# Order of routing, zero fill and row maps around a mixture-of-experts kernel's first dense chunk

### Which function is being tuned?

```python
def ffn(x):                      # _L0_ffn_ref; _L1_ffn_ref has relu in place of swiglu
    gate = x @ gate_w
    w, sel = top_k(gate, 2); w = softmax(w)
    h = swiglu(einsum('ecd,td->tec', W1, x) + b1)
    y = einsum('edf,tef->ted', W2, h) + b2
    return (take_along_axis(y, sel) * w).sum()

x = x + 0.5 * ffn0(layernorm(x)); x = x + attn0(layernorm(x)); x = x + 0.5 * ffn0(layernorm(x))
x = x + 0.5 * ffn1(layernorm(x)); x = x + attn1(layernorm(x)); x = x + 0.5 * ffn1(layernorm(x))
```

### What was edited?

In D0, each routing step of the sorted chunks gets another place between the steps j, on TensorE, ScalarE and VectorE: the first chunk's choice and placing move up, most steps of the second and third move down. The routine that makes the maps and the gather rows is cut in two: `map_steps` keeps its place beside the dense chunk or the attention, `posg_steps` (14 steps, about 17 VectorE instructions) moves beside the blocks of each sorted pass. On SyncE's queue the first zero fill goes ahead of the loads of the last four experts' weights.

```diff
@@ -468,20 +468,20 @@
                 pe_T(e, p1)
             elif j == 1:
                 pe_logits(e, p1)
-            elif j == 2:
+            elif j == 3:
                 e.wait_ge(R["lg"], p1.q + 1)
+                pe_rank_part(e, p1)
                 pe_T(e, p2)
-            elif j == 3:
-                pe_rank_part(e, p1)
+            elif j == 4:
                 pe_logits(e, p2)
-            elif j == 4:
+            elif j == 5:
                 e.wait_ge(R["lg"], p2.q + 1)
                 pe_T(e, p3)
-            elif j == 5:
                 e.wait_ge(M["off"], p1.nth)
                 pe_rank_part(e, p2)
+            elif j == 6:
                 pe_logits(e, p3)
-            elif j == 7:
+            elif j == 8:
                 e.wait_ge(M["off"], p2.nth)
                 pe_rank_part(e, p3)
             elif j == 10:
@@ -1103,13 +1103,13 @@
                 act_xn(e, p2)
             elif j == 2:
                 act_th(e, p1)
+            elif j == 3:
                 act_xnT(e, p2)
-            elif j == 3:
                 act_xn(e, p3)
-            elif j == 4:
+            elif j == 5:
                 act_th(e, p2)
                 act_xnT(e, p3)
-            elif j == 6:
+            elif j == 7:
                 act_th(e, p3)
             elif j == 10:
                 act_combT(e, D0)
@@ -1595,7 +1595,7 @@
 
         NEAR = 12582912.0
 
-        def place_end_steps(e, g):
+        def map_steps(e, g):
 
             done = g.place0 + 3 * PLACE_PART
             place = M["place"]
@@ -1678,6 +1678,14 @@
             yield
             e.wait_ge(place, done + 23)
             e.tensor_scalar(rmap[g.p][:, :], bsum[:, :], float(P), None, ALU.mult).then_inc(M["map"], 1)
+
+        def posg_steps(e, g):
+
+            done = g.place0 + 3 * PLACE_PART
+            place = M["place"]
+            first = offs[:, 0:E]
+            b8, s8 = bigs[:, 0:E], sbase[:, 0:E]
+            e.wait_ge(M["map"], 2 * g.i + 2)
             e.scalar_tensor_tensor(out=delta[:, 0:E], in0=base[:, 0:E], scalar=-float(BS), in1=first, op0=ALU.mult,
                                    op1=ALU.add).then_inc(place, 1)
             yield
@@ -1845,7 +1853,7 @@
             for _ in range(n):
                 next(steps, None)
 
-        def dve_beside_d0(e, j, ends0):
+        def dve_beside_d0(e, j, choice1, map0):
             p1, p2, p3 = S0.parts
             if j == 0:
                 dve_top2(e, D0.m)
@@ -1853,26 +1861,28 @@
             elif j == 1:
                 dve_choice(e, D0.m)
                 dve_top2(e, p1)
+                some(choice1, 3)
                 dve_stats(e, p3)
             elif j == 2:
-                dve_choice(e, p1)
+                dve_place_part(e, p1)
             elif j == 3:
-                dve_place_part(e, p1)
-                dve_top2(e, p2)
+                some(choice1, PLACES)
             elif j == 4:
                 dve_comb(e, D0)
+                dve_top2(e, p2)
+            elif j == 5:
                 dve_choice(e, p2)
-            elif j == 5:
+            elif j == 6:
                 dve_place_part(e, p2)
                 dve_top2(e, p3)
-            elif j == 6:
+            elif j == 7:
                 dve_choice(e, p3)
-            elif j == 7:
+            elif j == 8:
                 dve_place_part(e, p3)
             elif j == 12:
                 dve_b2(e, D0)
-            if j >= 8:
-                some(ends0, 4 if j < 14 else 6)
+            if j >= 9:
+                some(map0, 4)
 
 
         TK = 2 * (2 * ROUNDS - 1)
@@ -1945,10 +1955,11 @@
             q = slice(a % 2 * 2 * S, (a % 2 + 1) * 2 * S)
             e.tensor_tensor(pS[:, q], msk[:, :], eS[:, q], ALU.mult).then_inc(A["p"], 1)
 
-        def dve_beside_s0(e, n):
+        def dve_beside_s0(e, n, posg0):
             if n == 0:
                 dve_a0_norm(e, 0)
                 dve_late(e)
+            some(posg0, 4)
             for i in range(searched(n), searched(n + 1)):
                 dve_a0_topk(e, i // TK, i % TK, i % TK + 1)
             if n == NBLK - 3:
@@ -1957,7 +1968,7 @@
 
         COMBINE_A0 = {5 + 2 * t: t for t in range(GT)}
 
-        def a0_steps(e, a, ends1):
+        def a0_steps(e, a, map1):
 
             b, r = a // 8, a % 8
             if b > 0 and r == 3:
@@ -1976,11 +1987,9 @@
             if a - 1 in RANK_A0:
                 yield from place_part_steps(e, S1.parts[RANK_A0[a - 1]])
             elif a - 2 in RANK_A0 and RANK_A0[a - 2] == 2:
-                yield from itertools.islice(ends1, 12)
+                yield from itertools.islice(map1, 12)
             elif a - 3 in RANK_A0 and RANK_A0[a - 3] == 2:
-                yield from itertools.islice(ends1, 13)
-            elif a - 4 in RANK_A0 and RANK_A0[a - 4] == 2:
-                yield from ends1
+                yield from map1
 
             if 2 <= b <= 6 and r == 0:
                 dve_a0_x(e, b - 2)
@@ -1995,9 +2004,9 @@
                 yield from a0_norm_steps(e, b + 1)
 
         def dve_a0(e):
-            ends1 = place_end_steps(e, S1)
+            map1 = map_steps(e, S1)
             for a in range(8 * B):
-                beside = a0_steps(e, a, ends1)
+                beside = a0_steps(e, a, map1)
                 if a >= LEAD:
 
                     for i in range(TK):
@@ -2164,7 +2173,8 @@
 
                 dve_stats(e, S3.parts[2])
 
-        def dve_beside_s1(e, n):
+        def dve_beside_s1(e, n, posg1):
+            some(posg1, 2)
             if n == 2:
                 dve_a0_x(e, B - 1)
                 dve_stats(e, D1.m)
@@ -2196,7 +2206,7 @@
             elif j == 15:
                 dve_stats(e, p2)
 
-        def dve_beside_d2(e, j, ends2):
+        def dve_beside_d2(e, j, map2):
             p1, p2, p3 = S2.parts
             if j == 0:
                 dve_stats(e, p3)
@@ -2218,9 +2228,11 @@
             elif j == 12:
                 dve_b2(e, D2)
             if j >= 9:
-                some(ends2, 4 if j < 14 else 6)
-
-        def dve_beside_s2(e, n):
+                some(map2, 5)
+
+        def dve_beside_s2(e, n, posg2):
+            if n >= 11:
+                some(posg2, 3)
             if 1 <= n < FB + 3:
                 dve_a1_key(e, n - 1)
             if n == 1:
@@ -2230,7 +2242,9 @@
             elif n >= NBLK - 4 and n < NBLK - 1:
                 dve_a1_step(e, n - NBLK)
 
-        def dve_beside_s3(e, n):
+        def dve_beside_s3(e, n, posg3):
+            if n >= 3:
+                some(posg3, 2)
             if n == 0:
                 dve_a1_tail(e, NC - 1)
             elif n == 1:
@@ -2258,22 +2272,26 @@
             dve_stats(e, D0.m)
             dve_xn(e, D0.m)
             dve_stats(e, S0.parts[0])
-            ends0 = place_end_steps(e, S0)
-            dve_dense(e, D0, lambda e, j: dve_beside_d0(e, j, ends0))
-            dve_blocks(e, S0, dve_beside_s0)
+            map0 = map_steps(e, S0)
+            choice1 = choice_steps(e, S0.parts[0])
+            dve_dense(e, D0, lambda e, j: dve_beside_d0(e, j, choice1, map0))
+            posg0 = posg_steps(e, S0)
+            dve_blocks(e, S0, lambda e, n: dve_beside_s0(e, n, posg0))
             dve_a0(e)
-            dve_blocks(e, S1, dve_beside_s1)
+            posg1 = posg_steps(e, S1)
+            dve_blocks(e, S1, lambda e, n: dve_beside_s1(e, n, posg1))
             dve_dense(e, D1, dve_beside_d1)
-            ends2 = place_end_steps(e, S2)
-            dve_dense(e, D2, lambda e, j: dve_beside_d2(e, j, ends2))
-            some(ends2, PLACES)
-            dve_blocks(e, S2, dve_beside_s2)
-            ends = place_end_steps(e, S3)
+            map2 = map_steps(e, S2)
+            dve_dense(e, D2, lambda e, j: dve_beside_d2(e, j, map2))
+            posg2 = posg_steps(e, S2)
+            dve_blocks(e, S2, lambda e, n: dve_beside_s2(e, n, posg2))
+            ends = map_steps(e, S3)
             for p in range(-1, PAIRS):
                 dve_a1_step(e, p, ends)
             for _ in ends:
                 pass
-            dve_blocks(e, S3, dve_beside_s3)
+            posg3 = posg_steps(e, S3)
+            dve_blocks(e, S3, lambda e, n: dve_beside_s3(e, n, posg3))
             dve_dense(e, D3, dve_beside_d3)
 
 
@@ -2517,8 +2535,7 @@
             load_x(0, 0, CT)
             load_first(0)
             load_x(1, CT, NT)
-            for n in range(1, 4):
-                load_first(n)
+            load_first(1)
             e.wait_ge(s_zero, 1)
             areas = xsc[0:E * CAP, :].rearrange("(e c p r) d -> c p e (r d)", e=E, c=PARTS, p=P)
 
@@ -2526,6 +2543,8 @@
 
                 e.dma_start(areas[c], qn[:, 0:CN].unsqueeze(1).to_broadcast([P, E, CN])).then_inc(s_fill[c], 16)
             fill(0)
+            for n in range(2, 4):
+                load_first(n)
 
             t0 = tab["m0"].rearrange("(e p) c -> p e c", p=P)
             for n in range(4):
```

### Where does the old version spend its time?

One profiled execution on the slowest core, in us unless ns is written; L12 is line 12 of the kernel. 1 busy time (PEld: TensorE's weight loads), 2 busy tenths in 40 slices (PEclk: granted clock), 3 DMA queues, 4 the chain that ended last, 5 costly groups with the idle time before them and its releaser, 6 DMA issues.

```text
span 1076.5 us, 17822 instructions
## 1 busy us (share of the span) xinstructions
PE 948.5 (88%) x4996; PEld 719.4 (67%) x4996; DVE 783.2 (73%) x3201; ACT 565.6 (53%) x1329; POOL 458.1 (43%) x538
## 2 busy tenths in 40 slices
PE   5779988999999998867997888989899989988993
PEld 3457866777787776756984566856566756656962
DVE  5584799999999999995565764448578776856324
ACT  3335664555554554523763443877567657642631
POOL 1620049998658867853005552013502040141043
PEclk9898975555555555555998998999899999998997
DMA  9826613000420000005683214530100000004842
GB/s 309 288 86 216 197 53 140 13 13 13 81 19 13 8 1 9 13 27 169 186 276 84 75 42 151 171 103 21 35 1 2 1 20 2 1 30 147 261 137 64
DMA packets 65184, 93.67 MB, mean 87 GB/s; under 512 B 12336, under 2 KB 43200, under 8 KB 64960
## 3 DMA queue, kind: packets, MB, share of 16 engines
q1 hardware_dynamic: 47424, 71.55, 22.0%
q0 software_dynamic: 6144, 12.60, 3.9%
q10 hardware_dynamic: 11520, 8.39, 2.4%
HBM read 69.94 MB, written 28.86 MB: 92 GB/s over the span
## 4 chain that ended last, share of the span: by engine, by line
PE 51%; DVE 9%; another core or an unknown queue 6%; issue 5%; POOL 5%; ACT 3%; DMA 0%; ACTq 0%; SPq 0%; POOLq 0%; DVEq 0%
PE bank L831 9%; PE bank L434 5%; PE bank L391 4%; PE bank L816 4%; PE bank L447 4%; PE bank L581 3%; PE bank L403 3%; PE bank L806 3%; PE bank L800 2%; PE bank L567 2%; PE bank L550 2%; POOL vb L1940 2%; DVE vb L1910 2%; DVE sg L1912 2%
## 5 line engine op out<-in xcount | busy, mean ns | idle before, releaser
L2320 POOL DMA_INDIRECT yg<-ys,posg x96 | 95.1, 991 | 136.7 <-issue 63.4
L1910 DVE MAX8 vb<-sg 128x8 f32<-128x256 f32 x384 | 142.1, 405 | 0.0
L1940 POOL TENSOR_SCALAR vb<-sS,vb 128x256 f32<-128x256 f32 x126 | 116.1, 933 | 54.8 <-DVE vb L1910 54.7
L2304 POOL DMA_INDIRECT xsc<-xnS,posu x96 | 95.8, 998 | 54.5 <-DVE posu L1590 29.5
L581 PEld LDWEIGHTS bank<-kn,qn 128*128 128x128 f32 x512 | 111.8, 320 | 1.5 <-ACT qn L1196 1.1
L391 PE MATMUL bank<-xnT,ws 128*128 128x512 f32 x192 | 102.9, 668 | 5.7 <-ACT vbM L1038 4.0
L581 PE MATMUL bank<-kn,qn 128*128 128x17 f32 x512 | 106.2, 348 | 1.0 <-ACT qn L1196 0.7
L1190 ACT ACTIVATE hb<-sS,negm 128x256 f32<-128x256 f32 x128 | 58.0, 503 | 91.7 <-POOL negm L2336 70.1
L1912 DVE MATCH_REPLACE8 sg<-vb,sg 128x256 f32<-128x256 f32 x256 | 101.8, 401 | 0.0
L434 PE MATMUL bank<-xbT,ws 128*128 128x256 f32 (+1 forms) x480 | 101.3, 349 | 0.5 <-DVE hbM L1761 0.5
L1946 POOL TENSOR_TENSOR hb<-vb,hb 128x512 f32<-128x512 f32 x63 | 80.2, 1273 | 36.1 <-ACT hb L1190 27.0
(11 more groups left out here) (245 smaller groups left out, 1935.0 us busy)
## 6 DMA issues: line engine op xcount, KB each, us to landing
ws<-tab_m SPq DMA_DIRECT2D x48, 450.0 KB, 4.1
ws<-tab_m SPq DMA_DIRECT2D x56, 321.0 KB, 3.6
xsc<-qn SPq DMA_DIRECT2D x3, 2048.0 KB, 11.6
xb<-xsc SPq DMA_DIRECT2D x48, 128.0 KB, 4.0
ys<-ysb ACTq DMA_DIRECT2D x48, 128.0 KB, 3.2
pk<-packed SPq DMA_DIRECT2D x1, 3209.0 KB
tab_m<-packed SPq DMA_DIRECT2D x5, 512.0 KB
ws<-packed SPq DMA_DIRECT2D x8, 256.0 KB, 5.5
```

Source lines behind the costliest of these rows:

```text
L1910: e.max(m8s[:, m:m + 8], s).then_inc(A["tk"], 1)
L1940: i = e.tensor_scalar(msk[:, n * S:n * S + S], sS[:, s:s + S], m[:, n, TOPK - 1:TOPK], None, ALU.is_ge)
L2304: e.indirect_dma_start(xsc[:, :], at(posu[g.p], t, k), xnS[:, g.tile(t)], None).then_inc(s_sc, 16)
L2320: e.indirect_dma_start(yg[:, y:y + D], None, ys[:, :], at(posg[g.p], g.order[t], k)).then_inc(s_g[t % GY], 16)
```

### How long did it take before?

| | |
|---|---|
| time, median of 3 | 1084.49 us (1080.06 to 1089.39) |
| the profiled execution's own time | 1078.65 us |
| its span in the trace | 1076.5 us |
| TensorE busy | 948.5 us (88%) |
| VectorE busy | 783.2 us (73%) |
| ScalarE busy | 565.6 us (53%) |
| GpSimd busy | 458.1 us (43%) |

### What happened to the run time?

Run time went up by 0.64%.

The changed kernel takes 1090.09 us (median of 30 runs, 1081.42 to 1097.23) against 1082.64 us before (30 runs, 1075.26 to 1095.27): 7.45 us more by the medians, a ratio of 1.0064 with a 95% interval of 1.0047 to 1.0081. It is slower, by less than 1%. Its profiled execution took 1087.44 us.

A forecast was written before the change was run, and what follows sets the result against it. The prediction saw no engine as the limit in the first dense chunk and laid its stalls to crowded DMA. Its terms, 3.4 - 3 - 1.5, came to about minus 1 us: 1083 us, range 1071 to 1093.

The forecast's parts named there:

- late scatters: First sorted stage: the third chunk's scatters start near 59.6, not 56.16 us, putting 3.4 us on the path.
- work taken off VectorE: Small VectorE instructions moved away: 3 us gained at the attention's end, 1.5 us ahead of the other sorted passes.
- The stalls: First dense chunk: waits of 10.09 us on ScalarE and 2.54 us on VectorE were expected to stay, perhaps moved.
- the crowded DMA: First dense chunk: DMA engines 0.85 busy between 27 and 56 us, taken as the source of the stalls.
- The second chunk's ranks: Beside the first dense chunk: ranks come near 48.5 us instead of by 42.99, behind a dense step evicted from 44.99.
- The first blocks waited last for their rows: First sorted blocks: waits for rows, up to 2.2 us at once, put the scatters' 3.4 us delay on the path.
- About 3 us were to come out of the attention: End of the attention: about 17 small VectorE instructions leave, at most 3.7 us, counted as 3.
- 1.5 more ahead of the other passes: Ahead of the other sorted passes: another 1.5 us gained, an estimate.
- The rival that I named for the slower side: Last weights behind 2 MB of zeros and later ranks double the 10 us stall: about 1096 us; chance 0.13.

### Why was the prediction wrong?

The forecast was no change: 1083 us, about 1 us under the kernel before. Measured were 1090.09 against 1082.64, a ratio of 1.0064 (1.0047 to 1.0081): a loss clear of the noise. That the time still lies within 1% and within the range given was luck, as the steps that led there did not hold.

The main cause of the loss: the new order puts the second and third chunks' scatters into one unbroken run of 16 indirect DMAs (43.75 to 63.98 us), during which TensorE's signals come up to 13 us late, just at the dense steps beside which VectorE makes the block maps. The row map comes at 81.58 instead of 74.11 us, and the first sorted block starts 7.40 us later. A single pause of 2.33 us in that run, with the rest of the change as it is, brought the first block from 92.65 to 82.58 us and the kernel to 1079.64 us, 0.9968 of the kernel before (0.9944 to 0.9992).

In the forecast's sum late scatters cost 3.4 us, and work taken off VectorE gave back 3 and 1.5. In place of the first term stands the late row map with 7.40 us at the first block; of the other two no gain shows in the time. One by one:

- The stalls (10.09 us of ScalarE and 2.54 us of VectorE in the first dense chunk before) were put down to the crowded DMA. Wrong, and with it the expectation that they would stay whatever the order. In the changed kernel the worst one, 12.51 us, ends in a stretch where the DMA engines are 0.28 busy. With the second and third chunks' scatters held back and all fills and copies in place, no wait of ScalarE after 45 us was over 3.52 us. The stalls follow GpSimd's runs of indirect DMAs, and the change regroups those.
- The second chunk's ranks were to slip to about 48.5 us, its scatters to start near 49.5, and the third chunk's 3.4 us later than before. The slip is there, but shorter, and the end of it lies on the other side. The ranks came at 42.81 us (before: 37.96, well ahead of the row at 42.99 from which the forecast read them), since the dense step ahead of them was evicted from 39.70 us on and not from 44.99. The scatters started at 43.75 (before: 41.74). The third chunk's followed straight on at 54.17, 2 us sooner than before, and all were issued at 63.98 us; before, 66.24.
- The first blocks waited last for their rows, so the scatters were taken to lie on the path. This is the step that missed the path. The wait for rows was real, but the rows were not late because of the scatters: SyncE issued their loads only after the row map, 11.1 us ahead of the first block in both kernels. The scatters were done first both times. With the map made in one go (63.14 us) the first block did not wait for rows at all, and the kernel took 1086.61 us.
- About 3 us were to come out of the attention, and 1.5 more ahead of the other passes. From the first sorted block to the first block of the second sorted pass the profiles have 417.1 us before and 415.3 after, so 1.8 and not 3. From there to the third pass they have 166.9 and 164.7, and to the fourth 318.6 and 323.0; it is one profile each. With the order of routing put back, the moved gather rows and zero fill left a ratio of 0.9996 (0.9959 to 1.0033), so no gain of 4.5 us shows in the time.
- The rival that I named for the slower side, a 10 us stall stretched by as much again by late weights and later ranks, rightly looked to the stall and had its size and reasons wrong: the longest grew by 2.4 us, and what cost was where it fell. The zero fill ahead of half the weights and the moved gather rows together made no difference that shows: with both in place and the order put back the time was that of the kernel before, 1081.49 against 1083.12 us. The new order alone, with the fill where it was, took 1092.53 us.

### What carries over to other kernels?

When a consumer's wait ends on a releaser that the trace can't name, compare the time at which the semaphore was raised with the producer's recorded end before blaming bandwidth; here the producer was TensorE, and what lined up with its late signals was another engine's run of indirect DMAs. Look at how such runs are grouped and what must be signalled while they last: a short pause at the right place can be worth more than starting them sooner. And follow a wait for data back to what let its load be issued: here it was a map on VectorE that was dealt out beside steps that were themselves held up.

### What did the runs show of the hardware?

In the first 100 us TensorE's signals, a median 14 ns behind the recorded end over the whole trace, were up to 13.4 us late within runs of GpSimd's indirect DMAs in the changed kernel, and up to 15.6 us with the map made in one go. Those still held at a run's end came free together soon after the start of its last DMA, in nine such runs of the kernels measured here: 3.6 to 4.0 us after it in the five runs of 16, 2.3 to 2.6 us in the four runs of 8. It is not only the first stage: in the kernel before, two signals of the last dense chunk that TensorE's rows put at 1046.0 and 1048.8 us, beside 18 gathers from 1033.4 to 1054.8 us, are 13.3 and at least 10.3 us late and come free at 1059 us. Not every signal in a run is held: in the first dense chunk the first one seen over 1 us late was due 4.3 to 7.5 us into its run.

Nor is it TensorE's signals alone. With the map made in one go, five of VectorE's came 0.4 to 1.2 us late at the end of the run, and the last four matmuls of a dense step were themselves recorded with 0.45 to 1.84 us of idle time before each, with no releaser named. Why the signals are held, and whether it is the signal or the end of the matmul itself, no run here tells. Whether pauses among the gathers of the later stages would pay was not tried.
